# One gather in 64 fetched row by row from the sync engine

## The diff under test

In each of the steps 15, 23, ..., 191 GpSimd leaves out the last of the eight gathers. The sync engine turns the 128 row numbers of that group into one row of `row_names`, loads them into registers eight at a time, and issues one transfer of 1 KB for each into `wg_sb` (the weights of `support`, no longer read by then; two halves used in turn). These 128 transfers are spread over eight steps, 16 a step, beginning in program order twelve steps before the step that uses them. TensorE waits for them and reads that group from `wg_sb`. `apart` is padding; it gives its place to `row_names`. `LOADED` is 198 and `WIN` is 8.

```diff
@@ -88,6 +88,14 @@
 BEGIN = KV_LAST + 2
 EVERY = 12
 LOADED = BEGIN + FULL * EVERY + 12
+SP_STEPS = [s for s in range(2 * WIN - 1, LOADED, WIN)]
+ROWS_STEP = P // WIN
+
+
+def by_sp(s, j):
+    return s in SP_STEPS and j == HALF - 1
+
+
 assert BEGIN + FULL * EVERY + 16 < STEPS_G
 
 
@@ -309,7 +317,8 @@
         is_low = [alloc(early, f"is_low{h}", [P, P, HALF], BF16) for h in range(2)]
         iota_x = alloc(early, "iota_x", [P, P, HALF], BF16)
         nought = alloc(early, "nought", [P, 2 * (P + 4)])
-        apart = alloc(early, "apart", [P, 432 - E * HC])
+        apart = alloc(early, "apart", [P, 432 - E * HC - P])
+        row_names = alloc(early, "row_names", [P, P], I32)
         xa = alloc(early, "xa", [P, GB, D])
         xf = alloc(early, "xf", [P, GB, D])
         xn = alloc(early, "xn", [P, GB, D])
@@ -436,6 +444,8 @@
         flags_summed = sem("flags_summed")
         dest_done = sem("dest_done")
         xa_in = sem("xa_in")
+        names_in = sem("names_in")
+        sp_rows = [sem(f"sp_rows{k}") for k in range(2)]
         xf_in = sem("xf_in")
         conv_done = sem("conv_done")
         is_low_done = sem("is_low_done")
@@ -616,6 +626,7 @@
                 sp.wait_ge(ff2_done, FULL + 1)
                 sp.wait_ge(xnb_stored, STORES)
                 sp.wait_ge(resid_stored, 16 * FULL)
+                sp.wait_ge(summed, (SP_STEPS[-1] + 1) * UNITS)
                 for g in range(3):
                     if g < 2:
                         load_rows(xb[g], xnb, g, xb_in[g])
@@ -633,7 +644,27 @@
                 sp.dma_start(resid[row:row + blocks(g) * P, :].rearrange("(t p) d -> p t d", p=P),
                              fin[:, 0:blocks(g), :]).then_inc(resid_stored, 16)
 
+            def fetch_rows(s):
+                w, part = (s + 5) // WIN, (s + 5) % WIN
+                use = w * WIN + WIN - 1
+                if use not in SP_STEPS:
+                    return
+                if part == 0:
+                    sp.wait_ge(dst_done, w + 2)
+                    with nc.allow_non_contiguous_dma(reason="128 row numbers, turned into one row"):
+                        sp.dma_start(row_names[0:1, :], t_dst[w % 2][:, WT - 1:WT]).then_inc(names_in, 16)
+                    sp.wait_ge(names_in, 16 * (w - SP_STEPS[0] // WIN + 1))
+                    if use - 2 * WIN in SP_STEPS:
+                        sp.wait_ge(summed, (use - 2 * WIN + 1) * UNITS)
+                for lo in range(part * ROWS_STEP, (part + 1) * ROWS_STEP, HALF):
+                    _, which = nc.values_load_multi_w_load_instructions(
+                        row_names[0:1, lo:lo + HALF], [mybir.EngineType.SP], min_val=0, max_val=NB * P - 1,
+                        skip_runtime_bounds_check_because="row numbers that the gather takes as they are")
+                    for r in range(HALF):
+                        sp.dma_start(wg_sb[lo + r:lo + r + 1, w % 2, :], support[ds(which[r], 1), :]).then_inc(sp_rows[w % 2], 16)
+
             for s in range(STEPS_G + 2):
+                fetch_rows(s)
                 for b in kv_at(s):
                     g = b // GB + 1
                     if b % GB == 0 and g <= FULL:
@@ -796,6 +827,8 @@
                 if s % WIN == 0 or s * HALF == FIRST:
                     pool.wait_ge(dst_done, converted(s))
                 for j in range(HALF):
+                    if by_sp(s, j):
+                        continue
                     if j % 2 == 0 and s >= ROWS:
                         pool.wait_ge(summed, (s - ROWS) * UNITS + j // 2 + 1)
                     col = s % WIN * HALF + j
@@ -1001,11 +1034,15 @@
                 h, o = s % ROWS, s % HOTS
                 pe.wait_ge(hot_done, s + 1)
                 for q in range(UNITS):
-                    pe.wait_ge(gathered[h][q], (s // ROWS + 1) * 32)
+                    pe.wait_ge(gathered[h][q], (s // ROWS + 1) * 32 - 16 * sum(
+                        n % ROWS == h and by_sp(n, q * 2 + 1) for n in range(s + 1)))
+                    if by_sp(s, q * 2 + 1):
+                        pe.wait_ge(sp_rows[s // WIN % 2], 16 * P * (SP_STEPS.index(s) // 2 + 1))
                     if s:
                         pe.wait_ge(carried, (s - 1) * HALF + (q + 1) * 2)
                     for t in range(2):
-                        last = pe.matmul(ps[q][:, t * D:(t + 1) * D], lhsT=hot[o][:, q * 2 + t, :], rhs=rows[h][:, q * 2 + t, :],
+                        last = pe.matmul(ps[q][:, t * D:(t + 1) * D], lhsT=hot[o][:, q * 2 + t, :],
+                                         rhs=wg_sb[:, s // WIN % 2, :] if by_sp(s, q * 2 + t) else rows[h][:, q * 2 + t, :],
                                          start=True, stop=True)
                     last.then_inc(summed, 1)
 
```

More of the change, by code:

```diff
@@ L396, in program @@
         dve_passed = sem("dve_passed")
-        sp_passed = sem("sp_passed")
         e_ready = sem("e_ready")
```

## The computation

```python
xn = _layernorm(x, axis=-1)
support = xn @ weight
msgs = edge_val[:, None] * support[edge_col]              # 200,000 rows of 256 floats
agg = jax.ops.segment_sum(msgs, edge_row, num_segments=6250)
gnn = relu(agg + bias + xn)
x = x + gnn + attention_and_mlp(xn)                       # _L0_mix_ref
x = x + experts(_layernorm(x))                            # top 2 of 8
```

## Where the time went without the edit

| what | value |
|---|---|
| time, median of 3 runs | 3542.87 us (3535.6 to 3548.91) |
| profiled execution | 3542.03 us, its span 3540.3 us, mean granted clock 0.807 |
| busy: PE, DVE, POOL, ACT | 2515.7, 2074.8, 2201.6, 1265.7 us |
| chain that ended last | PE 32%, DVE 26%, issue 17%, another core or an unknown queue 12% |
| gathers (L802, POOL) | 1624 of 971 ns, 1577.5 us busy, 815.9 us idle before them |
| products with the rows (L1008, PE) | 3248 of 442 ns, 930.1 us busy, 461.1 us idle before them |
| additions to R (L1672, DVE) | 1624 of 420 ns, 682.6 us busy, 973.7 us idle before them |

### Its profile

One profiled execution on the slowest core, in us unless ns is written; L12 is line 12 of the kernel. 1 busy time (PEld: TensorE's weight loads), 2 busy tenths in 40 slices (PEclk: granted clock), 3 DMA queues, 4 the chain that ended last, 5 costly groups with the idle time before them and its releaser, 6 DMA issues.

```text
span 3540.3 us, 38203 instructions
## 1 busy us (share of the span) xinstructions
PE 2515.7 (71%) x10319; PEld 1872.2 (53%) x10319; DVE 2074.8 (59%) x4780; ACT 1265.7 (36%) x2742; POOL 2201.6 (62%) x2112
## 2 busy tenths in 40 slices
PE   6777764567766577675775766857758765699998
PEld 3665653344444354453544544545445443588887
DVE  8999995344444555645546465565565554755521
ACT  3222211344444343333333433433334332355543
POOL 0576667666666666666666666666666664456654
PEclk9666655788877788887878888878879877699999
DMA  3111133344435344433453453444443334566542
GB/s 110 41 36 36 30 95 54 102 102 109 104 97 112 92 101 110 103 96 105 99 109 103 98 114 107 102 103 104 110 103 98 106 98 154 187 163 135 118 96 45
DMA packets 422663, 352.98 MB, mean 100 GB/s; under 512 B 253830, under 2 KB 363980, under 8 KB 422348
## 3 DMA queue, kind: packets, MB, share of 16 engines
q0 software_dynamic: 106672, 244.73, 26.2%
q1 hardware_dynamic: 307308, 98.01, 12.8%
q10 hardware_dynamic: 8496, 8.09, 0.7%
HBM read 285.06 MB, written 60.91 MB: 98 GB/s over the span
## 4 chain that ended last, share of the span: by engine, by line
PE 32%; DVE 26%; issue 17%; another core or an unknown queue 12%; DMA 5%; POOL 3%; ACT 3%; DVEq 2%; POOLq 0%; SPq 0%; ACTq 0%
PE ps L1008 10%; DVE R L1672 9%; PE ps L1074 5%; PE ps L1082 5%; PE ps L1198 4%; PE ps L1186 3%; DMA slots<-rec,st_pos 2%; DMA out<-y_w,zt 2%; ACT hot L1324 2%; POOL slots L776 1%; PE ps L1025 1%; DVEq L1672 1%; DVE is_low L1657 1%; PE ps L1042 1%
## 5 line engine op out<-in xcount | busy, mean ns | idle before, releaser
L802 POOL DMA_INDIRECT rows<-support,t_dst x1624 | 1577.5, 971 | 815.9 <-issue 440.6
L1008 PE MATMUL ps<-rows,hot 128*128 128x256 f32 x3248 | 930.1, 442 | 461.1 <-DVE R L1672 385.9
L1672 DVE TENSOR_TENSOR R<-R,ps 128x256 f32 x1624 | 682.6, 420 | 973.7 <-remote 367.2
L1008 PEld LDWEIGHTS ps<-rows,hot 128*128 128x128 f32 x3248 | 702.5, 224 | 678.1 <-issue 565.5
L1324 ACT ACTIVATE hot<-is_low,t_w 128x128 f32<-128x128 bf16 x1624 | 691.9, 514 | 376.1 <-remote 298.3
L776 POOL DMA_INDIRECT slots<-rec,st_pos x224 | 324.7, 1450 | 253.8 <-issue 97.2
L844 POOL DMA_INDIRECT out<-y_w,zt x112 | 177.3, 1583 | 176.6 <-DVE y_w L1996 89.8
L949 PE MATMUL ps<-spread,piece 128*128 128x64 bf16 x1568 | 198.2, 302 | 120.7 <-DVE spread L1563 120.7
L949 PEld LDWEIGHTS ps<-spread,piece 128*128 128x128 bf16 x1568 | 189.7, 146 | 134.7 <-issue 78.8
L1074 PE MATMUL ps<-xnT,w_sb 128*128 128x512 f32 (+1 forms) x416 | 198.1, 628 | 52.8 <-ACT uT L1350 50.2
L1198 PE MATMUL ps<-w_all,h_t 128*128 x896 | 207.8, 386 | 3.3 <-DVE y_w L1996 3.3
(11 more groups left out here) (285 smaller groups left out, 2901.9 us busy)
## 6 DMA issues: line engine op xcount, KB each, us to landing
rows<-support,t_dst POOLq DMA_INDIRECT x1624
zt<-routed SPq DMA_DIRECT2D x56, 268.0 KB
xa<-in_x SPq DMA_DIRECT2D x24, 512.0 KB
w_all<-in_L_ffn_W SPq DMA_DIRECT2D x16, 512.0 KB
R<-zeros SPq DMA_DIRECT2D x1, 6400.0 KB, 29.5
xin<-in_x SPq DMA_DIRECT2D x12, 512.0 KB
support<-sup_sb ACTq DMA_DIRECT2D x12, 512.0 KB
xf<-in_x SPq DMA_DIRECT2D x12, 512.0 KB
```

The lines of the kernel that those rows point to most:

```text
L802: pool.indirect_dma_start(out=rows[h][:, j, :], out_offset=None, in_=support, in_offset=bass.IndirectOffsetOnAxis(ap=t_dst[a][:, col:col + ...
L1008: last = pe.matmul(ps[q][:, t * D:(t + 1) * D], lhsT=hot[o][:, q * 2 + t, :], rhs=rows[h][:, q * 2 + t, :], start=True, stop=True)
L1672: dve.tensor_tensor(out=there, in0=there, in1=ps[q][:, t * D:(t + 1) * D], op=ALU.add).then_inc(carried, 1)
```

## Timing with the edit

New time over old: 1.1868, so slower.

| | before | after |
|---|---|---|
| median of 10 runs each | 3548.74 us | 4207.97 us |
| lowest and highest | 3525.01 to 3560.41 us | 4198.03 to 4229.1 us |
| ratio, 95% interval | | 1.1868 [1.1837, 1.1899] |
| profiled execution, its span | 3542.03, 3540.3 us | 4220.76, 4219.0 us |
| mean granted clock | 0.807 | 0.761 |

A forecast was written before the change was run, and what follows sets the result against it. GpSimd, TensorE and VectorE were taken to set the gather stage's pace in turn; 23 gathers of 1.25 us save at most 29 us, about half (14 us) reaching the end, with no wait for rows: 3529 us, range 3508 to 3580.

The forecast's parts named there:

- A row costs about 0.5 us, 8 us a step, so TensorE needn't wait: Sync engine in the gather stage: a single-row transfer about 0.5 us, 8 us against a step of 11.9 us.
- The 0.43 us price: Sync engine: 0.43 us for a bias broadcast, taken as one of the nearest prices for a row.
- 0.72 us for a column load: Sync engine: 5.73 / 8 = 0.72 us for a column load, listed among the nearest prices for a row.
- the 0.74 us that a row was allowed: Gather stage: with 16 rows in a step of 11.9 us, a row may cost 0.74 us with its register load.
- The rows are asked for five to twelve steps ahead: Gather stage: rows requested five to twelve steps ahead of their use, so TensorE shouldn't wait for them.
- The strongest way to slower: Sync engine's rows: 0.80 us each, 102 us a window instead of 95, TensorE waiting 7 us in 23 windows; slower: 0.28.
- The sync engine mostly waits: Gather stage: the sync engine, given 16 more row transfers a step, was said to mostly wait now.
- About half of 29 us is gained by the skip: GpSimd's gathers: 23 fewer save at most 29 us; about half, 14 us, reaches the end, the rest lengthens buffer waits.
- TensorE's idle times that the prediction gave for it: Gather stage around 1510 us: TensorE idles 1.32 and 0.75 us, its waits being partly for gathered rows.

The follow-up runs named there:

- one group in 128: Against the kernel after, the sync engine fetches one group out of every 128 instead of 64 (12 groups instead of 23): 3637.59 us, ratio 1.024 to the kernel before.

## Afterwards

### Why the prediction was wrong

The main cause of the 659 us is the time that the sync engine needs to issue 128 rows by address from a register while GpSimd gathers. In the kernel after they take 120 us on average and with the row numbers and the other transfers 127 us a window, where the kernel before took 95 us for its eight steps; 17 windows of the later part lose 32 us each, 550 us. The other 129 us are lost by step 55, where VectorE waits (196 us in eleven waits from 640 us on, none in the kernel before) for blocks of `x` whose loads stand behind rows in the sync engine's program; the prediction had no term for these loads.

- *A row costs about 0.5 us, 8 us a step, so TensorE needn't wait.* This is the step that failed. About 0.5 us is right while GpSimd is still (0.52 us); while it gathers a row took 1.15 us, and 1.26 us where the gathers paused least (one group in 128 fetched so, 162 us for 128 rows). The 0.43 us price was read from bias loads at 20 us, and GpSimd's first gather starts at 593 us. The one price that was read beside gathers, 0.72 us for a column load at 601 us, was set aside, though it lay just under the 0.74 us that a row was allowed. All of them were also prices of one instruction, where a row here is three and a share of a register load: of the 120 us, 58 are the spacing of the two register instructions, which at the quiet pace would take 17. With fixed addresses, one instruction a row, the same 2944 transfers took 65 us in a window and the kernel 3544.33 us, against 3546.57 before.
- *The rows are asked for five to twelve steps ahead.* True in the program, and of no help: a lead covers a delay, not a rate. The sync engine fell behind window by window (TensorE waited 9 us ahead of the sixth group fetched by it, 47 us ahead of the seventh) until its own pace was the pace of the stage.
- *The strongest way to slower: a row at 0.80 us, 102 us a window, about 3700 us.* The right mechanism, mis-sized: the window took 127 us. With only 64 of the 128 rows fetched in each window the kernel took 1.0028 [1.0002, 1.0054] of the time of the one before, so the loss hangs on the number of rows and not on what comes once a window.
- *The sync engine mostly waits.* It did: its longest wait before was 93 us, for VectorE. But its free time was worth less than it looked, since its instructions run slowly just while GpSimd gathers.
- *About half of 29 us is gained by the skip.* Too low. With the 23 gathers left out and no rows fetched in their place the kernel took 0.9881 [0.9836, 0.9926] of the time before, 26 to 58 us less (the two profiled executions differ by 20 us). Between 1200 and 2600 us GpSimd's waits for buffers were 234 us with the skip against 229 us before, so little of what was freed went into such waits. That GpSimd sets more of the stage's pace than these waits suggested fits this, but isn't shown by itself. TensorE's idle times that the prediction gave for it, 1.32 and 0.75 us around 1510 us, are those of the weight loads; the matmuls themselves stood for 0.95 and 0.06 us there.

That the gathers slow the rows is shown: with every second gather left out, 128 rows took 80 us instead of 120. It isn't the transfers as such or their landing (with fixed addresses, one instruction a row, the same 2944 transfers cost the kernel nothing), and it isn't the load of the DMA engines or TensorE's work alone: with the DMA engines at a share of 0.89 for a load of `x`, and again with TensorE busy for 5.00 of 5.00 us, rows went out at the quick pace as long as no gather ran. Why a gather holds the sync engine's instructions stays open, also whether its instruction or its transfers do: after the gather that ended at 1886.45 us instructions were held until 1888.38 us, and its last packet ended at 1887.90 us. It also stays open why neither the rows from fixed addresses (3544 us, one run) nor half of the rows (ratio 1.0028) give as fast a kernel as the skip without any rows (3512 us, ratio 0.9881).

The Trainium skill, "DMA: Bandwidth & Descriptors", section "Issuing engines are not separate DMA queues", says that starting DMAs from several engines saves only the sequencer's time to start them, "which is usually small relative to the DMA itself". Here the trace differs in size: issuing a 1 KB row took 0.5 to 1.3 us, and TensorE went on 1.3 us after the last row's issue, so the sequencer's time isn't small beside the transfer, and 128 of them set the pace. The same page of the Trainium skill, section "Rules for kernel authors", advises to merge many small transfers into a large one; the trace agrees, since one indirect DMA of 128 rows takes GpSimd 1.25 us and the same rows one by one take the sync engine 120 us.

### What to carry to other kernels

Work that is moved to an idle sequencer is priced by rate: instructions a window times the time of one, measured in the stretch where it will run and not in a quiet one. The 23 gathers of 1.25 us were worth 35 us here (3546.57 to 3511.93, interval 26 to 58), and their replacement occupied another engine for 23 x 120 us; a swap of a hundred to one needs that engine's whole rate to be spare. What stands behind the new work in the same program (here the loads of `x`) is delayed as well, and has to be on the bill.

### What the runs showed of the hardware

- Instructions of the sync engine are held while GpSimd issues indirect gathers: register moves of 0.029 us then last up to 0.70 us (from 1873 to 1888 us), and 128 rows with addresses from registers take about 49 us + 1.1 us for each us of gathers in between (80.0, 120.1 and 161.7 us at 29.8, 60.1 and 102.8 us).
- Without a gather they keep their quick pace (0.228, 0.037 and 0.029 us) beside a load that fills the DMA engines to a share of 0.89 and beside a TensorE that is always busy.
- The gathers themselves aren't slowed in return: 971 ns each before, 970 ns after.
- While GpSimd gathers, a transfer from a fixed address costs the sync engine about half of one with an address from a register, 65 us in one window (64 on average) against 120 us for 128 rows.
